# Scores of two rows in succession, and the stages of x, q and k one row further ahead, in a GroupNorm and attention kernel

### What does this kernel compute?

```python
def _gn(v, G=32, eps=1e-5):                      # statistics over rows, tokens and 4 channels
    g = v.reshape(B_, H_, W_, G, C_ // G)
    m = jnp.mean(g, axis=(1, 2, 4), keepdims=True)
    s = jnp.var(g, axis=(1, 2, 4), keepdims=True)
    return ((g - m) / jnp.sqrt(s + eps)).reshape(v.shape)

qkv = jnp.einsum('bglc,dc->bgld', gn_x, W_qkv) + b_qkv      # q, k, v of 2 heads x 64
score = jnp.einsum('bghlc,bghmc->bghlm', q, k) / C ** 0.5
score = softmax(score, axis=-1)
out = jnp.einsum('bghlm,bghmc->bghlc', score, v)
return x + out                                   # heads side by side again
```

### Which lines change?

The scores of rows u and u+1 are computed one after the other in the even steps, and none in the odd steps. The projection of q and k goes from row u+1 to row u+2, the transpose of x from u+3 to u+4, its copy from u+2 to u+3, the exponential from row u-1 to row u, the low half from u-2 to u-1. The DMA orders of SyncE move by one row likewise. On ScalarE the copy of x comes before the exponentials in even steps and after them in odd ones. On VectorE the row maxima come first in odd steps and near the end in even ones. The number of operations, buffers and banks is the same.

```diff
-    X_AHEAD = 2
+    X_AHEAD = 3
@@ schedule
-                order(run, next_image)
+                order(run, next_image, u % 2)
@@ sync
-                run(-2, transpose_low)
-                run(-7, store)
-                run(-1, transpose_high)
+                run(-1, transpose_low)
+                run(-6, store)
+                run(0, transpose_high)
@@ tensor
-                run(0, scores)
-                run(+1, project_qk)
+                if not odd:
+                    run(0, scores)
+                    run(+1, scores)
+                run(+2, project_qk)
                 run(0, project_v)
                 next_image(0)
                 run(-3, values)
-                run(+3, x_transpose)
+                run(+4, x_transpose)
@@ scalar
                 next_image(0)
-                run(-1, exponent, 0)
-                run(-1, exponent, 1)
-                run(+2, x_copy)
-                run(+1, qk_copy)
+                if not odd:
+                    run(+3, x_copy)
+                run(0, exponent, 0)
+                run(0, exponent, 1)
+                if odd:
+                    run(+3, x_copy)
+                run(+2, qk_copy)
                 run(0, v_high)
@@ vector
-                run(-2, p_low)
+                if odd:
+                    run(0, row_max, 0)
+                    run(0, row_max, 1)
                 run(-4, sums)
                 next_image(0)
                 run(-1, v_low)
                 next_image(1)
                 run(-4, divide)
                 next_image(2)
-                run(0, row_max, 0)
-                run(0, row_max, 1)
+                if not odd:
+                    run(0, row_max, 0)
+                    run(0, row_max, 1)
+                run(-1, p_low)
                 next_image(3)
                 next_image(MEASURE)
```

More of the change, by code:

```diff
@@ L250, in _, with order @@
                              x_img[0, :, part * LB:(part + 1) * LB, :]).then_inc(first_in[part], 16)
-            def order(run, next_image):
-                run(-2, transpose_low)
-                run(-7, store)
-                run(-1, transpose_high)
+            def order(run, next_image, odd):
+                run(-1, transpose_low)
+                run(-6, store)
+                run(0, transpose_high)
             schedule(sp, order)
```

### What did one profiled run look like?

The page is one execution under the profiler, slowest core; times in us unless marked ns, Lnnn a source line. Parts: engine busy times, 40 slices in busy tenths (PEclk is TensorE's granted clock), DMA queues, the critical chain, the costliest instruction groups (busy, mean ns, idle before and its releaser), DMA issues.

```text
span 3971.2 us, 148635 instructions
## 1 busy us (share of the span) xinstructions
PE 3840.7 (97%) x44133; PEld 2972.7 (75%) x44133; DVE 3773.3 (95%) x7138; ACT 3055.3 (77%) x8193; POOL 2426.1 (61%) x3089
## 2 busy tenths in 40 slices
PE   4999999999999999999999999999999999999999
PEld 3777777777776777767777677776777777777777
DVE  6999999989999999989999899998999999999998
ACT  2878778777777787777778687787878778787787
POOL 1657566565665656656566565655656566576787
PEclk9999999999999999999999999999999999999999
DMA  7999999999999999999999999999999999998989
GB/s 191 215 206 213 212 208 212 199 198 211 208 213 197 203 211 208 210 193 207 212 209 211 188 211 209 210 212 188 214 208 211 211 204 216 208 209 177 174 181 177
DMA packets 2441936, 809.84 MB, mean 204 GB/s; under 512 B 2179072, under 2 KB 2441600, under 8 KB 2441600
## 3 DMA queue, kind: packets, MB, share of 16 engines
q1 hardware_dynamic: 2311040, 679.97, 88.9%
q10 hardware_dynamic: 130560, 125.86, 10.7%
HBM read 134.42 MB, written 134.22 MB: 68 GB/s over the span
## 4 chain that ended last, share of the span: by engine, by line
PE 74%; DVE 13%; issue 8%; DMA 1%; ACT 1%; DVEq 1%; POOL 1%; SPq 0%; ACTq 0%; POOLq 0%
PE s_bank L300 21%; PE qk_bank L278 21%; PE o_bank L316 15%; PE v_bank L288 9%; PE xt_bank L270 5%; DVE neg_max L430 4%; DVE p_lo L437 4%; PE v_bank L285 3%; DVE bn L461 1%; DMA pt_lo<-p_lo 1%; DVE rsum L449 1%; DVE first_bn L466 1%; ACT prob L395 1%; DVE o_norm L456 1%; DVE v_lo L443 1%
## 5 line engine op out<-in xcount | busy, mean ns | idle before, releaser
L601 POOL TENSOR_SCALAR p_hi<-prob 128x1024 f16<-128x1024 f32 x1024 | 1110.0, 1084 | 1492.7 <-ACT prob L395 1251.7
L395 ACT ACTIVATE prob<-s_bank,neg_max 128x256 f32<-128x256 f32 x4096 | 1611.1, 487 | 269.7 <-POOL y_ring L617 128.3
L437 DVE SCALAR_TENSOR_TENSOR p_lo<-prob,p_hi 128x1024 f16<-128x1024 f32 x1024 | 1339.8, 1308 | 53.5 <-POOL p_hi L601 29.2
L430 DVE TENSOR_REDUCE neg_max<-s_bank 128x2 f32<-128x512 f32 x2048 | 1310.5, 682 | 44.1 <-PE s_bank L300 44.0
L376 ACT ACTIVATE qk<-qk_bank,b_in 128x256 f32<-128x256 f32 x2048 | 859.9, 472 | 568.8 <-PE qk_bank L278 567.2
L300 PE MATMUL s_bank<-qk 64*128 64x256 f32 x8192 | 1172.6, 404 | 29.9 <-issue 28.6
L278 PE MATMUL qk_bank<-xc,w_norm 128*128 128x256 f32 x4096 | 1164.6, 407 | 0.0
L617 POOL TENSOR_TENSOR y_ring<-image,o_norm 128x256 f32<-128x256 f32 x1024 | 999.0, 976 | 3.8 <-DMA out_dram<-y_ring 2.7
L278 PEld LDWEIGHTS qk_bank<-xc,w_norm 128*128 128x128 f32 x4096 | 697.8, 190 | 394.8 <-issue 332.1
L300 PEld LDWEIGHTS s_bank<-qk 64*128 64x128 f32 x8192 | 710.8, 187 | 252.4 <-issue 205.0
L316 PE MATMUL o_bank<-v_hi,pt_lo 128*128 128x65 f16 x8192 | 852.8, 193 | 35.0 <-issue 13.9
(11 more groups left out here) (72 smaller groups left out, 2125.3 us busy)
## 6 DMA issues: line engine op xcount, KB each, us to landing
out_dram<-y_ring SPq DMA_DIRECT2D x512, 256.0 KB, 2.7
image<-in_x_dram ACTq DMA_DIRECT2D x480, 256.0 KB, 3.4
pt_hi<-p_hi SPq DMA_TRANSPOSE x1024, 3.7
pt_lo<-p_lo SPq DMA_TRANSPOSE x1024, 3.2
image<-in_x_dram SPq DMA_DIRECT2D x4, 2048.0 KB, 16.1
w_in<-in_L_conv_W_qkv_dram SPq DMA_DIRECT2D x1, 192.0 KB, 2.3
b_in<-in_L_conv_b_qkv_dram SPq DMA_DIRECT2D x3, 0.5 KB, 2.0
```

What stands on the lines that cost most here:

```text
L395: ins = act.activation(prob[:, m, c:c + TOK], s_bank[m][h][:, a * TOK:(a + 1) * TOK], ACT.Exp, bias=neg_max[:, m, h, a:a + 1])
L430: dve.tensor_reduce(neg_max[:, m, h, :], s_bank[m][h][:, :].rearrange("p (a k) -> p a k", a=J), AX.X, ALU.max, negate=True).then_inc(max_d ...
L437: dve.scalar_tensor_tensor(out=p_lo[:, v % 2, :], in0=prob[:, v % 2, :], scalar=P_SCALE, in1=p_hi[:, v % 2, :], op0=ALU.mult, op1=ALU.subt ...
L601: pool.tensor_scalar(p_hi[:, v % 2, :], prob[:, v % 2, :], P_SCALE, 1.0, ALU.mult, ALU.mult).then_inc(phi_done, 1)
```

### What were the times without the change?

| What | Value |
|---|---|
| Median of 3 executions | 3975.16 us (3972.85 to 3979.83) |
| Span of the profiled execution | 3971.2 us |
| TensorE (PE) busy | 3840.7 us, 97% |
| VectorE (DVE) busy | 3773.3 us, 95% |
| ScalarE (ACT) busy | 3055.3 us, 77% |
| GpSimd (POOL) busy | 2426.1 us, 61% |
| Granted TensorE clock | 0.9 or more of full speed in every slice |

### What was expected?

TensorE was taken to set the pace in plain steps and VectorE in measure steps; 20 plain rows x 16 images x 0.12 us = 38 us off 3975 gave about 3937, stated as 3940 us, range 3890 to 3995.

### Did it help?

New time over old: 0.9982, so close to no change.

| | before | after |
|---|---|---|
| Median of 20 executions | 3975.53 us (3971.64 to 3984.9) | 3969.93 us (3962.32 to 3974.21) |
| Ratio to before | | 0.9982, 95% interval 0.9975 to 0.9988 |
| Span of the profiled execution | 3971.2 us | 3960.5 us |
| Two score groups | 2 x 1.07 us | 1.92 us |

The change gains 0.18%, 5.6 us by the medians and 10.7 us by the two profiled executions. 35 us were forecast. The time lies inside the stated range (3890 to 3995), but the gain is a sixth of the forecast and falls into the class "within 0.2%", which had a chance of 0.14.

What follows compares the result with a forecast made beforehand.

Steps and rivals of the forecast that it cites:

- within 0.2%: Whole kernel's time: a change of at most 0.2% either way from the time before, chance 0.14.
- The step that failed: Measure and finish steps: VectorE's work is not shortened, so 32 of 64 steps, and about so 12 finish steps, keep pace.
- The way to the other side: Measure steps: a two-row loop, 0.2 us over VectorE's 7.5, loses 50 us, ending near 3990; slower had chance 0.24.
- The mechanism on TensorE: Plain steps: two score groups in succession pay the 64-row/128-row weight change once for two rows, 0.12 us less a row.
- the sum: Whole kernel: 20 plain rows an image x 16 images x 0.12 us = 38 us gained.

### Why was the prediction wrong?

**The main cause.** In the measure steps (32 of an image's 64 steps, in which VectorE also takes statistics of the next image) and the 12 finish steps behind them the kernel was forecast to keep its pace. It lost 31.6 us there (rows 18 to 60 of the 16 images, 2549.2 to 2580.8 us), which took back three quarters of the 42 us won elsewhere ("row" here is counted by its p_lo). The larger part is in the measure steps: 17.0 us in their 28 middle rows, 20.4 if the last image, which has no such work, is left out. The new order ties a tighter ring between two engines there. In odd steps VectorE computes both row maxima first and v_lo, the low half of v, behind them; TensorE's v projection waits for v_lo, then come the values (attention times v), the transposes and the scores of the next two rows, and VectorE's next maxima need the first of them. In one pair of rows out of two it is longer, by 0.2 us, than the work that VectorE has to do in that time. That this ring is the cause was shown by shortening it: with x copied first by ScalarE in every step, and the transposes of x moved in odd steps into TensorE's wait for v_lo, the measure pairs took 7.43 us, the 28 rows 1660.5 us and the kernel 3926.41 us, 1.25% below the kernel before. With the copy moved alone and the transposes left, the 28 rows stayed at 1683.3 us, the kernel at 3955.62. Two other attempts to shorten the ring, with v_lo ahead of the odd maxima or between them, made the kernel slower (4382.16 and 4078.23 us), as other waits took its place.

The finish rows lost about 10 us by something else. VectorE is hardly idle there, but its p_lo, the low half of the probabilities, take longer (219.0 us in sum against 187.8), and the small operations between them give back only 23 us of that. With the scores not paired these rows lost as much, so it comes with the new leads and orders and not with the pairs; with x copied first about 2 us of it are left. What stretches those instructions has not been tested by itself.

**The step that failed** is the sentence that VectorE's work is not shortened, "so these 32 of 64 steps should keep their pace", and the 12 finish steps about so. VectorE was occupied without a gap at 3.72 to 3.75 us a row, and that says that it can't get faster, not that it won't get slower. An engine that is full has no slack, so any new wait on it shows at once in the time. The wait for v_lo that was read before the change (6.3 us in twenty steps on the weight loads) was the place where TensorE and VectorE already touched each other.

**The way to the other side** named a loop for every two rows and priced its harm at 50 us, 0.2 us for each of 256 pairs. The measure pairs lost 0.1 us on average (7.56 against 7.46), so about half of that, and the loop was another one: the one named went through ScalarE's exponentials and copies, the real one through TensorE's v projection, values, transposes and scores. ScalarE's copies do bind when they are moved: with v_lo ahead of the odd maxima VectorE waits for ScalarE's v_hi, and the kernel took 4382.16 us; with the copy of x behind all else in odd steps TensorE's transposes wait for it, and it took 4330.79 us. In the changed kernel's waits in measure steps (2150 to 2210 us) neither of the two stands.

**The mechanism on TensorE was right; that its size came out is partly luck.** The forecast took 0.12 us a row, read off the timeline as the price of changing between 64-row and 128-row weights. The direct reading agrees: two score groups in succession took 1.92 us and not 2 x 1.07, 0.22 a pair, and 0.96 for each is what the 128-row projection takes. What in the change of weights costs the time was not tested. Plain pairs, once settled, went from 7.32 to 7.09 us on average, 0.12 us a row. With VectorE and DMA relieved in both kernels (half of p_lo and of its transpose left out), the change is worth 0.119 us for a plain row and 0.114 for a measure row. But these are sums of a gain and a loss. With the scores not paired, and all else as changed, plain pairs took 7.48 us: the pairing brings 0.20 us a row, more than was forecast, and the new leads and orders take 0.08 back, of which the forecast had nothing. Which wait that is has not been settled. It is not VectorE's own work and not the DMA transposes, since with half of p_lo left out, and then half of its transpose too, settled plain pairs still took 7.06 and 7.09 us.

The stretch from row 4 to row 18 gave 18.0 us over 224 rows, 0.080 each, and not 0.12. It holds four of the short pairs of the old kernel and three of the long ones, and its first four rows, behind the passage, gained only 3.0 us. So this is no sign against the 0.12.

**What was left out of the sum:** the passage from one image to the next gained 21.8 us (it holds four plain rows, which were in the sum, so part of it is theirs). Five times the outer loop jumps back, and TensorE, VectorE and ScalarE stop for some microseconds. With the leads of x, q and k raised by one row in the old kernel and nothing else changed, the passages gained 16.3 us, and the time fell to 3963.64 us, ratio 0.9968, about as much as the whole change brings. Without these 16 us, which were not forecast, the change would have made the kernel slower; that it didn't is luck. Rows 18 to 60 of the last image, which are plain rows too and were not in the sum, gained 6.0 us. The account in one line, from the two profiled executions: -18.0 (plain) + 31.6 (measure and finish) - 21.8 (passages) - 2.3 (start and end) = -10.5 us, of 10.7 measured there.

### What carries over to other kernels?

An engine that is full in a stretch is not only a bound on the gain there; it is where a new order can lose. Before moving stages, write down for that engine each operation that another engine's next stage waits for, and what stands ahead of it in the new order; a long operation put ahead of a short one that somebody waits for closes a ring. When the other engine then waits in its order, look for work of its own that needs nothing new and move it into the wait: that one line was worth 29 us here.

### What did the runs show of the hardware?

The jump back of the outer loop stops TensorE, VectorE and ScalarE, and not at the same time. The trace of the kernel before has five such stops of TensorE, of 4.0 to 4.3 us and 491 us apart, as a loop of six rounds of two images has; behind its first 100 us it has no other over 1.7 us without anything to wait for. In the changed kernel ScalarE's timeline has 4.06 us, VectorE's 3.21 us and TensorE's 3.77 us without anything to wait for:

```profile
2268.03 0.47 ACT L370 ACTIVATE xc<-xt_bank,norm 128x256 f32<-128x256 f32 x1 [4.06 <-issue]
```

```profile
2267.34 0.18 DVE L454 RECIPROCAL rsum<-o_bank 128x4 f32<-128x4 f32 x1 [3.21 <-issue]
```

```profile
2267.51 3.40 PE L300 MATMUL s_bank<-qk 64*128 64x256 f32 x16 [3.77 <-issue]
```

The two score groups behind the stop took 3.40 us instead of 2.00. The busy table of that passage shows why; the number behind the five engines' columns is the granted clock. First 20 us of the kernel before, then two half microseconds of the changed one.

```profile
2262.00:2282.00 20.00, 14.26 (x121) 10.52 (x121) 9.78 (x20) 7.67 (x21) 6.21 (x9) 0.74 0.83 142
```

```profile
2268.00:2268.50 0.50, 0.50 (x4) 0.35 (x3) 0.23 (x1) 0.47 (x1) 0.00 (x0) 0.50 0.92 169
...
2270.50:2271.00 0.50, 0.50 (x5) 0.17 (x2) 0.50 (x2) 0.48 (x2) 0.00 (x0) 1.00 0.83 116
```

It is 1.00 in the stretches of full work and 0.74 on average over the 20 us. In the changed kernel it is 0.50 from 2267.0 to 2270.0 us, which holds most of the two score groups, and 1.00 again from 2270.5 on: these matmuls ran at 1.2 and not at 2.4 GHz. The Trainium skill, page "TensorE: Matmul & The Clock Gate", Part 1, states that this clock gate has two rates and that the lower one is the state of an engine without work; the trace agrees, with a clock of 0.50 behind the stop and 3.40 against 2.00 us for the same matmuls.

An instruction that stands between two dependent ones on the same engine can be nearly free. With v_lo between the reciprocal and the division that reads it, the two started 0.40 us apart, v_lo taking 0.31 of it; with v_lo moved elsewhere they still started 0.30 us apart (2380.58 and 2380.88).
